# Moving the last context row from VectorE to GpSimd, and the sums of squares from the attention stage to the FFN's steps

## The edit

In `fold_ctx` GpSimd makes one more operation: the plain sum goes to the third part of the tile, the doubled last row is added to it for the even part and taken off it for the odd part. The one-row operation on VectorE goes. The sums of squares stay in the attention stage for the first pair only (the first eight chunks); for the other pairs GpSimd squares and adds up the loaded x within the FFN's steps 8, 10, 11 and 13 of the pair before (`sums2`), 16 k-tiles in halves of 256 tokens. TensorE's small matmul that sums over the channels moves from the gates (`gates`) to a function of its own after step 1 (`tokens`), and its PSUM place changes.

```diff
@@ attention, sync
                     if least(h, 2):
-                        sp.wait_ge(added_ok, h - 1)
+                        sp.wait_ge(x1_sum, CT * (h - 1))
+                        sp.wait_ge(added_ok, min(h - 1, SQUARED))      # SQUARED = 2 * CH
@@ attention, gpsimd: fold_ctx
-                pool.tensor_tensor(ce[s][:, 0, :], cx[s][:, 0, :], cx[s][:, 1, :], ALU.add).then_inc(ce_ok, 1)
+                pool.tensor_tensor(ce[s][:, 2, :], cx[s][:, 0, :], cx[s][:, 1, :], ALU.add).then_inc(ce_ok, 1)
                 pool.tensor_tensor(ce[s][:, 1, :], cx[s][:, 0, :], cx[s][:, 1, :], ALU.subtract).then_inc(ce_ok, 1)
                 pool.wait_ge(vl2_ok, h + 1)
                 pool.wait_ge(ce_ok, 2 * (h + 1))
-                pool.tensor_tensor(ce[s][:, 2, :], ce[s][:, 0, :], vl2[s][:], ALU.subtract).then_inc(eo_ok, 1)
+                pool.tensor_tensor(ce[s][:, 0, :], ce[s][:, 2, :], vl2[s][:], ALU.add).then_inc(dc_ok, 1)
+                pool.wait_ge(dc_ok, h + 1)
+                pool.tensor_tensor(ce[s][:, 2, :], ce[s][:, 2, :], vl2[s][:], ALU.subtract).then_inc(eo_ok, 1)
@@ attention, gpsimd: token_sums
-                if h is None:
+                if h is None or h >= SQUARED:
                     return
@@ attention, tensor
-                    pe.wait_ge(ce_ok, 2 * (f + 1))
+                    pe.wait_ge(dc_ok, f + 1)
@@ attention, scalar
-                if g is not None:
+                if g is not None and g < SQUARED:
                     act.activation(xt[s][:], xo[s][:], ACT.Square).then_inc(sq1_ok, 1)
@@ attention, vector
-                    dve.wait_ge(k_part, 3 * f + 2)
-                    dve.scalar_tensor_tensor(kf[s][0:1, 0, :], vl2[s][0:1, :], L / 2.0, by[0:1, 0, :], ALU.mult, ALU.add).then_inc(dc_ok, 1)
@@ ffn, sync: no reload of red2
-                    if o == 8 and not is_last(i):
-                        sp.wait_ge(t_mm, i + 1)
...
-                        sp.dma_start(red2[:], x1_squares[bass.ds(i + 1, 1), :, :].rearrange("a p t -> p (a t)")).then_inc(r_in, 16)
@@ ffn, gpsimd                                   # CK = 4 k-tiles per chunk, L = 256
+            def sums2(i, s, c):
+                at = SUMS2 * (i - 1)
+                pool.wait_ge(x_in[s][c], 16 * (i // 2 + 1))
+                for k in range(c * CK, (c + 1) * CK):
+                    if k == 0:
+                        pool.wait_ge(t_mm, i)
+                        pool.wait_ge(r_in, 16)
+                        pool.tensor_tensor(red2[:], xr[s][:, 0, :], xr[s][:, 0, :], ALU.mult).then_inc(sum2_ok, 1)
+                        continue
+                    for h in range(2):
+                        n, v, total = at + 1 + 4 * (k - 1) + 2 * h, xr[s][:, k, h * L:(h + 1) * L], red2[:, h * L:(h + 1) * L]
+                        pool.wait_ge(sum2_ok, n)
+                        pool.tensor_tensor(square[:], v, v, ALU.mult).then_inc(sum2_ok, 1)
+                        pool.wait_ge(sum2_ok, n + 1)
+                        pool.tensor_tensor(total, total, square[:], ALU.add).then_inc(sum2_ok, 1)
...
                     norm3(i, 1 - s, o)
+                    if o in SUMS2_AT and not is_last(i):          # {8: 0, 10: 1, 11: 2, 13: 3}
+                        sums2(i + 1, 1 - s, SUMS2_AT[o])
                     for im, _, _, om in mask_steps(i, s, u, o):
                         if (om >= GT or not first(im)) and om % GT >= 2:
                             load_next(im, om)
@@ ffn, tensor: out of gates(i), after step 1
+            def tokens(i):
+                pe.wait_ge(r_in, 16)
+                pe.wait_ge(k_set, N_SET)
+                if not first(i):
+                    pe.wait_ge(sum2_ok, SUMS2 * i)
+                for q in range(QT):
+                    mm = pe.matmul(sq2[:, q:q + 1], red2[:, q * P:(q + 1) * P], ones[:, 0:1], start=True, stop=True)
+                mm.then_inc(t_mm, 1)
```

More of the change, by code:

```diff
@@ L87, in attention_phase @@
     AFTER_W = 4
+    SQUARED = 2 * CH
     stack = ExitStack()
@@ L357, in token_sums @@
                 if c == 0:
-                    if least(b, 2):
-                        pool.wait_ge(sums_out[bb % 2], 16 * (it + bb // 2))
                     pool.tensor_tensor(total[:], xt[s][:, 0, :], xt[s][:, 1, :], ALU.add).then_inc(added_ok, 1)
@@ L369, in token_sums @@
                     pool.wait_ge(added_ok, n_ready)
-                    pool.dma_start(x1_squares[bass.ds(it + bb // 2, 1), :, bb % 2 * L:(bb % 2 + 1) * L].rearrange("a p t -> p (a t)"), total[:]).then_inc(sums_out[bb % 2], 16)
+                    pool.dma_start(x1_squares[:, bb % 2 * L:(bb % 2 + 1) * L], total[:]).then_inc(sums_out[bb % 2], 16)
             def step(it, k):
@@ L390, in _ @@
             for s in range(2):
-                pool.wait_ge(sums_out[s], 16 * (NB // 2 - s))
+                pool.wait_ge(sums_out[s], 16)
         @block.tensor
@@ L444, in step @@
                     if f is not None:
-                        pe.wait_ge(dc_ok, f + 1)
+                        pe.wait_ge(k_sb, f + 1)
                     else:
@@ L509, in last_rows @@
                     act.wait_ge(eo_ok, h - 1)
-                    act.wait_ge(dc_ok, h - 1)
                 act.activation(vl2[s][:], vl[s][:], ACT.Copy, scale=2.0).then_inc(vl2_ok, 1)
@@ L598, in step @@
                         act.wait_ge(x1_out[s], 16 * (4 * it + kk // 2))
-                        act.wait_ge(sq1_ok, g - 1)
+                        act.wait_ge(sq1_ok, min(g - 1, SQUARED))
                     act.activation(xo[s][:, :, 0:P - 1], bu[:].rearrange("p b (h t) -> p (b h) t", h=2)[:, :, 0:P - 1], ACT.Copy).then_inc(odd_sb, 1)
@@ L698, in step @@
                     dve.wait_ge(q_mm, f + 1)
-                    dve.wait_ge(k_part, 3 * f + 2)
-                    dve.scalar_tensor_tensor(kf[s][0:1, 0, :], vl2[s][0:1, :], L / 2.0, by[0:1, 0, :], ALU.mult, ALU.add).then_inc(dc_ok, 1)
                     if least(f, 1):
                         dve.wait_ge(p_sum, 2 * f)
-                    dve.wait_ge(dc_ok, f + 1)
                     dve.wait_ge(k_part, 3 * f + 3)
@@ L731, in step @@
                         dve.wait_ge(x1_out[s], 16 * (4 * it + kk // 2))
-                        dve.wait_ge(added_ok, g - 1)
+                        dve.wait_ge(added_ok, min(g - 1, SQUARED))
                     dve.wait_ge(w_rec, g + 1)
@@ L853, in ffn_phase @@
         eps = sb("eps2", [P, 1])
+        square = sb("square", [P, L])
         red2, red3 = sb("red2", [P, T]), sb("red3", [P, T])
@@ L874, in ffn_phase @@
         w_rows = [ps_g, acc[2], acc[3], ps_b]
-        sq2 = ps_t[:, 2 * GC:2 * GC + QT]
+        sq2 = ps_b[:, 0:QT]
         x_in = [x_in_first, [sem(f"x1_in1_{c}") for c in range(NCH)]]
@@ L883, in ffn_phase @@
          st3_mm, std3, r3t_ok, rb3_mm, r3_ok, xn3_ok, cmax_ok, smax_ok, csum_ok, xsum_ok,
-         feat_ok, row_out, flag_mm, flag_ok, bn_ok, std_ok, guess_ok, off_ok, sign_ok, fin_ok, cut_ok, top_ok, kth_ok, mask_ok, bad_ok) = map(sem, (
+         feat_ok, row_out, flag_mm, flag_ok, bn_ok, std_ok, guess_ok, off_ok, sign_ok, sum2_ok, fin_ok, cut_ok, top_ok, kth_ok, mask_ok, bad_ok) = map(sem, (
              "k2_in", "w_sums_spread", "w_sums_ok", "w_sums_mm", "w_cols_ok", "gsum_mm", "gmean_ok", "g_centred", "g_hi", "g_lo", "lora_sum_ok", "lora_sum_mm", "lora_sums_ok", "aug_hi", "s_hi", "aug_ok", "ident16_ok", "red2_in", "k2_set", "x_hi", "x_lo", "x_lo2", "sq_ok", "part_ok", "sqsum_ok", "sq_fold",
@@ L887, in ffn_phase @@
              "st3_mm", "std3", "rstd3_ok", "r3_mm", "r3_ok", "xn3_ok", "cmax_ok", "smax_ok", "csum_ok", "xsum_ok",
-             "feat_ok", "row_out", "flag_mm", "flag_ok", "bn_ok", "std_ok", "guess_ok", "off_ok", "sign_ok", "fin_ok", "cut_ok", "top_ok", "kth_ok", "mask_ok", "bad_ok"))
+             "feat_ok", "row_out", "flag_mm", "flag_ok", "bn_ok", "std_ok", "guess_ok", "off_ok", "sign_ok", "sum2_ok", "fin_ok", "cut_ok", "top_ok", "kth_ok", "mask_ok", "bad_ok"))
         again = []
@@ L894, in ffn_phase @@
         TOKENS = 15
+        SUMS2 = 1 + 4 * (KT - 1)
+        SUMS2_AT = {8: 0, 10: 1, 11: 2, 13: 3}
         NORM3 = {2 + 2 * c: c for c in range(NCH)}
@@ L946, in _ @@
                 load_w(1, c)
-            sp.dma_start(red2[:], x1_squares[0, :, :]).then_inc(r_in, 16)
+            sp.dma_start(red2[:], x1_squares).then_inc(r_in, 16)
             def pair(i, s, u):
                 for o in range(OT):
-                    if o == 8 and not is_last(i):
-                        sp.wait_ge(t_mm, i + 1)
-                        if isinstance(i, int) and i == NPAIR - 2:
-                            sp.wait_ge(sums_out[1], 16 * NPAIR)
-                        sp.dma_start(red2[:], x1_squares[bass.ds(i + 1, 1), :, :].rearrange("a p t -> p (a t)")).then_inc(r_in, 16)
                     for c in range(WQ):
@@ L1109, in gates @@
                     pe.wait_ge(raw_ok, 2 * i)
[L1110 to L1115, removed]
                 for q in range(QT):
@@ L1172, in pair @@
```

(6 more changed lines are left out.)

## The computation

```python
def _L0_xattn_ref(Q, K, V):            # K and V are both the context
    qf, kf = fft(q, axis=2), fft(k, axis=2)
    corr = ifft(qf * conj(kf), axis=2).real
    w, idx = top_k(corr.transpose(0, 1, 3, 2), topk)      # topk = int(2 * log(256))
    w = softmax(w, axis=-1)
    for i in range(topk):              # rows past the end repeat the last row
        g = minimum(idx[:, :, None, :, i] + pos, L - 1)
        out = out + w[:, :, None, :, i] * take_along_axis(v, g, axis=2)

def _L0_ffn_ref(x, W, b, A, B, gate_w, gate_b):
    # x @ W.T + b, plus one of four LoRA ranks chosen per token by a gate
    ...

x = x + _L0_xattn_ref(_layernorm(x), ctx, ctx)
x = x + _L0_ffn_ref(_layernorm(x), ...)
x = x + _L1_xattn_ref(_layernorm(x), ctx, ...)    # channel attention: masks and features
x = x + _L1_ffn_ref(_layernorm(x), ...)           # experts
```

## Baseline

| | value |
|---|---|
| measured, median (lowest to highest) | 3229.28 us (3222.1 to 3231.03) |
| profiled execution, its time and its span | 3221.85 us, 3220.1 us |
| TensorE matmul busy | 2921.2 us, 91% |
| VectorE busy | 2743.1 us, 85% |
| ScalarE busy | 2258.1 us, 70% |
| GpSimd busy | 1578.7 us, 49% |
| granted TensorE clock, mean | 0.97 |

### Its profile

One profiled execution on the slowest core, in us unless ns is written; L12 is line 12 of the kernel. 1 busy time (PEld: TensorE's weight loads), 2 busy tenths in 40 slices (PEclk: granted clock), 3 DMA queues, 4 the chain that ended last, 5 costly groups with the idle time before them and its releaser, 6 DMA issues. The chain is left out here.

```text
span 3220.1 us, 47965 instructions
## 1 busy us (share of the span) xinstructions
PE 2921.2 (91%) x13554; PEld 1595.2 (50%) x13554; DVE 2743.1 (85%) x7168; ACT 2258.1 (70%) x5947; POOL 1578.7 (49%) x1161
## 2 busy tenths in 40 slices
PE   5999999999999996899999999999999999838886
PEld 3666666666666664445444454444445444412332
DVE  4999999999999997676888979788897978778996
ACT  6878888888888763665675857667586766467773
POOL 5899989998999994001212112121211212015776
PEclk8999999999999998999999999999999999859997
DMA  5555555555555544354564737456473744453664
GB/s 196 173 178 159 162 176 171 159 165 175 169 159 167 176 125 149 104 148 140 154 195 131 211 112 205 151 155 186 134 216 107 205 151 129 111 198 146 246 250 165
DMA packets 272044, 532.26 MB, mean 165 GB/s; under 512 B 32664, under 2 KB 132760, under 8 KB 248992
## 3 DMA queue, kind: packets, MB, share of 16 engines
q1 hardware_dynamic: 245600, 422.17, 42.0%
q10 hardware_dynamic: 15168, 71.34, 7.8%
q0 software_dynamic: 11008, 35.66, 3.3%
HBM read 401.07 MB, written 128.02 MB: 164 GB/s over the span
## 5 line engine op out<-in xcount | busy, mean ns | idle before, releaser
L1057 PE MATMUL acc<-xh,wq 128*128 128x512 f16 x4096 | 1204.5, 381 | 45.7 <-DVE x_first L1714 16.4
L1057 PE MATMUL acc<-xl,wq 128*128 128x512 f16 x2048 | 758.1, 380 | 0.0
L1276 ACT ACTIVATE unused<-c_first,minus_guess 128x256 bf16<-128x256 f32 x1024 | 505.2, 494 | 266.5 <-DVE minus_guess L1588 224.1
L1057 PEld LDWEIGHTS acc<-xh,wq 128*128 128x128 f16 x4096 | 399.2, 98 | 530.6 <-DVE x_first L1714 22.0
L986 POOL DMA_DIRECT2D c_first<-ctx_pairs x120 | 66.4, 554 | 859.1 <-DVE mk L1639 848.7
L1057 PEld LDWEIGHTS acc<-xl,wq 128*128 128x128 f16 x2048 | 200.9, 98 | 243.1 <-issue 2.5
L439 PEld LDWEIGHTS bu<-m_iz,zf 128*128 128x128 f32 x2048 | 278.9, 191 | 49.9 <-issue 35.2
L439 PE MATMUL bu<-m_iz,zf 128*128 128x128 f32 (+2 forms) x2048 | 293.0, 301 | 4.7 <-DVE zf L640 4.7
L458 PE MATMUL bx<-m_ic,pf 128*128 128x256 f32 x1024 | 239.5, 387 | 35.2 <-POOL pf L343 35.2
L458 PEld LDWEIGHTS bx<-m_ic,pf 128*128 128x128 f32 x1024 | 191.7, 192 | 70.9 <-POOL pf L343 46.9
L1258 ACT ACTIVATE unread<-cf 128x256 bf16<-128x256 f32 x256 | 106.1, 415 | 129.1 <-DVE feat_pair L1687 92.7
(11 more groups left out here) (358 smaller groups left out, 7019.3 us busy)
## 6 DMA issues: line engine op xcount, KB each, us to landing
wq<-w_split SPq DMA_DIRECT2D x512, 256.0 KB, 3.2
c_first<-ctx SPq DMA_DIRECT2D x64, 512.0 KB, 6.8
xt<-xT SPq DMA_DIRECT2D x64, 512.0 KB, 6.4
x_pairs<-xo SPq DMA_DIRECT2D x64, 512.0 KB, 3.3
c_first<-ctx_pairs POOLq DMA_DIRECT2D x128, 256.0 KB, 4.7
x<-xn_pairs SPq DMA_DIRECT2D x32, 1024.0 KB, 5.6
out_pairs<-ost SPq DMA_DIRECT2D x32, 1024.0 KB, 5.0
x_first<-x SPq DMA_DIRECT2D x15, 2048.0 KB, 7.6
```

The source lines that it names most:

```text
L1057: return pe.matmul(acc[b][:], ws[(WQ * o + k // CK) % WR][:, k % CK, a, :], x[:, k, :], start=start, stop=False)
L1276: act.activation(signs[:, u // 2, t] if n == COUNTS - 1 else unused[u % 2][:], ct[k % CR][:, t], ACT.Sign, bias=guess[q % 2][:, u:u + 1], ...
```

## Timing with the edit

Change in run time: +4.0%.

The kernel is slower: 3355.6 us median (3353.48 to 3357.41) against 3225.74 us, a ratio of 1.0401 with a 95% interval of 1.0381 to 1.0421. (The median of 3229.28 us given above for the kernel before is that of three runs; 3225.74 us is that of four.) The prediction had the side right and the size wrong: it said 3266 us, and its range ended at 3308. The profiled execution has a span of 3351.7 us.

What follows compares the result with a forecast made beforehand. It took a closed TensorE, VectorE and GpSimd chain to bound attention and TensorE (177 of 180 us busy) the FFN. 3229 - 5 (attention) + 42 (FFN) = 3266 us, range 3222 to 3308.

Steps and rivals of the forecast that it cites:

- Attention gives back about 5 us: Attention stage: of 41 us of VectorE work that vanish, only about 5 us come back, mostly at its end.
- the chain that sets a chunk: Attention: TensorE's correlation matmuls and first product, VectorE's two multiplications, then GpSimd's sums, folds, split part, spectrum sums; 18.76 us.
- GpSimd's operations hold VectorE's feature operations, 15 to 33 us per pair: FFN: 30 to 45 two-SBUF-input VectorE operations per pair lose up to 0.73 us each beside GpSimd, 15 to 33 us.
- The delayed loads cost little: FFN: third chunk's sums hold back two context loads by about 13 us, read some 3 us after them; no separate price.
- VectorE's 30 us of idle time per pair absorb most of it, so that 6 us per pair are left on TensorE: FFN: 15 to 33 us of holds against VectorE's 30 idle; 6 us per pair put on TensorE, 42 in all.
- The rival named: Attention: VectorE, busy 343 of 360 us, is the limit; half of 41 us returns, FFN absorbs load: 3209 us; faster 0.18.

## Looking back

### Why the prediction was right about the side and wrong about the size

The time rose from 3225.7 to 3355.6 us, by 4.0%; 3266 us was forecast, within 3222 to 3308. The main cause is the sums of squares that GpSimd makes in the FFN, in two ways of about the same size. Their reads hold VectorE's operations with two SBUF inputs: with fills in place of the sums, GpSimd as busy but reading nothing, the kernel took 3283.9 us. And the third chunk's sums stand in GpSimd's program ahead of two context loads: with the loads put first and all sums made, it took 3285.7 us. With both edits it took 3226.2 us, and the kernel before, measured beside it, 3224.3.

**Attention gives back about 5 us: right in kind, 1.5 us in size.** The forecast said that VectorE's one-row operation (0.66 us per chunk) lies beside the chain that sets a chunk. In the trace after, a chunk still takes 18.77 us, and what was freed is waiting. The timeline of one attention chunk of the kernel after, with start us, us, engine and line, and in brackets the idle time ahead and what ended it:

```profile
779.73 3.72 PE L460 MATMUL bx<-m_ic,pf 128*128 128x256 f32 x16 [0.58 <-POOL pf L347]
...
787.71 2.38 POOL L281 TENSOR_TENSOR zf<-prod_e 128x1024 f32<-128x1024 f32 x1 [2.78 <-DVE prod_e L635]
...
795.05 0.48 DVE L710 SCALAR_TENSOR_TENSOR wk<-co,top,bz 128x256 f32<-128x256 f32 x1 [0.55 <-ACT bz L593]
...
798.50 3.72 PE L460 MATMUL bx<-m_ic,pf 128*128 128x256 f32 x16 [0.61 <-POOL pf L347]
```

GpSimd waits 2.78 us for VectorE's products where it waited 1.28 us, VectorE now waits 0.55 us for ScalarE's exponentials, and TensorE waits the same 0.6 us for GpSimd's spectrum sums. TensorE's first matmul of the FFN starts at 1280.1 us, at 1281.6 us before. GpSimd's added fold fits in only because its token sums leave: with the fold alone, and the sums of squares still in the attention stage, the kernel took 3244.8 us, 20.9 more than the kernel before.

**GpSimd's operations hold VectorE's feature operations, 15 to 33 us per pair: the mechanism was right, the size a little under it, 12 us.** Over all 512 feature operations of the FFN the mean rose from 0.593 to 0.733 us, which is 71 us. Nearly all of it lies in six pairs, 12 us in each. The forecast had 30 to 45 operations per pair held, by up to 0.73 us; in the trace 26 per pair ran beside a sum, and most of them lost 0.40 or 0.51 us. VectorE's timeline in the kernel after:

```profile
1841.56 0.82 DVE L1710 CUSTOM_DVE_ANT_0 cf<-mk,xr 128x256 f32<-128x256 uint8 x1
...
1842.31 0.93 DVE L1716 CUSTOM_DVE_ANT_0 sf<-xr,cf 128x256 f32<-128x256 f32 x1
...
1843.17 0.41 DVE L1716 CUSTOM_DVE_ANT_0 sf<-xr,cf 128x256 f32<-128x256 f32 x1
```

and GpSimd's beside it:

```profile
1841.42 0.68 POOL L1018 TENSOR_TENSOR square<-xr 128x256 f32<-128x256 f32 x1
1842.17 0.79 POOL L1020 TENSOR_TENSOR red<-red,square 128x256 f32<-128x256 f32 x1
1850.52 0.61 POOL L1018 TENSOR_TENSOR square<-xr 128x256 f32<-128x256 f32 x1 [7.56 <-DMA xr<-x_pairs]
```

A feature operation beside a sum takes 0.82 or 0.93 us; the first one after GpSimd's pause begins takes 0.41. The Trainium skill, in "SBUF — State Buffer" under "Who interferes with whom", says that a VectorE instruction with two SBUF inputs contends with a GpSimd instruction that reads SBUF and not with one that only writes it. The run with fills agrees: one group of its feature operations had a mean of 0.626 us where the whole change had 0.780 and the kernel before 0.645.

**The delayed loads cost little: wrong.** The forecast named them (two loads held back by about 13 us, read some 3 us after they were issued) and gave them no price of their own. They are worth 70 us: that much came back when the loads were put ahead of the sums. GpSimd, in the kernel after, issues two loads, makes 12 us of sums, and issues the other two at 1893.19 us. VectorE meanwhile:

```profile
1896.95 1.09 DVE L1598 BATCH_NORM_STATS2 st<-c_first 128x6 f32<-128x128 f32 x4 [6.80 <-DMA c_first<-ctx_pairs]
...
1899.35 8.36 DVE L1511 TENSOR_TENSOR xl<-xr,xh 128x2048 f16<-128x2048 f32 x2
1907.63 4.03 DVE L1603 SCALAR_TENSOR_TENSOR minus_guess<-slope,st 128x8 f32<-128x8 f32 x1
```

The wait of 6.8 us (7.4 us per pair over six pairs) is one part of it. What follows was not foreseen: VectorE reaches its two low parts at 1899.35 us, GpSimd starts its own at 1900.32, and the two engines hold each other, so that VectorE takes 8.36 us for what took twice 2.29, and GpSimd 11.31 for what took twice 4.07. VectorE's first guess behind them takes 4.03 us, where it had a mean of 0.50. The features have little part in it: their mean is 0.721 us with the loads first and 0.733 in the whole change.

**VectorE's 30 us of idle time per pair absorb most of it, so that 6 us per pair are left on TensorE: wrong, and this is the step that failed.** A pair grew by 20.9 us, and VectorE's busy time by 19.3 us: nothing was absorbed on balance. The holds by themselves show it most plainly: with the loads put first, VectorE's features took 65 us longer than before the change, and the kernel 62 us. The 30 us were read off a busy share (150 of 180 us), not off what ended the idle time. Of the 30 us per pair, 12.5 us are waits within VectorE's and ScalarE's search by turns (74.7 us in six pairs, before and after alike), and some 9 us are short gaps, also the same in both; neither shrank though VectorE came late. Only the waits for ScalarE ahead of the low parts and the first guess (16.1 + 14.5 + 18.0 = 49 us in six pairs, 8 us per pair) were used up, and the wait for context (7.4 us per pair) took their place. So of VectorE's 30 us per pair only some 8 were room.

TensorE's waits in the six pairs show what reached it, in the kernel after (the tile and line that waited, the one waited for; us in total, times, longest us). In the kernel before, the same waits come to 19.5 us, all of them for VectorE.

```profile
PE acc L1072 <- DVE x_first L1737: 32.2, 10, 4.6
PE acc L1072 <- DVE xr L1737: 30.9, 12, 4.5
PE ps_r L1144 <- DVE rstd L1547: 16.3, 5, 3.8
PE ps_g L1159 <- DVE low_rest L1587: 16.2, 6, 3.3
```

Where 6 us per pair were forecast, TensorE's waiting grew by 14.2 us per pair, 13.2 of them for VectorE and 1.0 for GpSimd's low parts (6.2 us in six pairs). The other 6.7 us are a longer busy time of the same matmuls at a lower granted clock, for which the forecast had no term.

The rival named, that VectorE was the real limit in attention and the time would fall to 3209 us, did not come: the one-row operation went and a chunk still took 18.77 us.

### What to carry to other kernels

Before work is put on an engine "with room", list what its neighbours do in those steps: GpSimd's reads lengthened VectorE's operations with two SBUF inputs here from 0.42 to 0.82 or 0.93 us each, though no wait names it, and it shows only in the mean duration of unchanged instructions. Take idle time as slack only after reading what ends it: the waits of two engines that work by turns recurred here at their full length (74.7 us in six pairs, before and after). In an engine's program put the issue of loads that are ready ahead of computation, since moving two loads ahead of 12 us of sums was worth 70 of 130 us here.

### What the runs showed of the hardware that was not expected

Between the features and the sums the hold is one-sided. Beside a stream of GpSimd operations, a feature operation doubled, while GpSimd's own went only from 0.61 to 0.68 and from 0.73 to 0.79 us. It is not so with every short operation: beside VectorE's addition of 128x1024 elements (1.22 us) a square of GpSimd took 1.66 us. With two long operations on each side, both lost: VectorE's low parts went from 2.29 to 4.3 us in the mean, and GpSimd's from 4.07 to a median of 6.0 us.

TensorE's granted clock fell in some of the stretches in which VectorE let it wait. The rows of two 15 us stretches of the kernel after (stretch, its length, busy us and instructions of TensorE, its weight loads, VectorE, ScalarE and GpSimd, TensorE's mean granted clock, DMA share, GB/s):

```profile
1735.00:1750.00 15.00, 9.53 (x38) 5.11 (x37) 11.80 (x53) 7.91 (x23) 2.23 (x4) 0.66 0.34 102
1750.00:1765.00 15.00, 15.00 (x76) 7.31 (x74) 10.98 (x31) 9.65 (x39) 0.00 (x0) 1.00 0.26 78
```

In the first, TensorE was busy for 9.5 of 15 us, its idle time ended by VectorE, and the mean clock granted was 0.66, between the two levels of 1.2 and 2.4 GHz; in the next it was back at 1.00, which is 2.4 GHz. It did not fall each time: from 1855 to 1870 us TensorE was busy for 11.56 us at a mean of 1.00. Over six pairs the same matmuls took 40 us more of busy time (1139.6 against 1099.6 us) at a mean of 0.96 instead of 1.00. How much of the loss the clock adds by itself was not separated from the waits; with fills in place of the sums and the loads put first, the mean was back at 1.00 over six pairs.
